# A four-part transformer block: expert rows gated and added into x in DRAM per tile, h split straight from its PSUM banks

### What is the reference?

```python
x = x + L0_xattn(layernorm(x), ctx)        # 16 heads of 16, x is 8 x 512 x 256, ctx 8 x 512 x 128
x = x + L0_ffn(layernorm(x))               # mixture of experts, below
x = x + L1_xattn(layernorm(x), ctx)
x = x + L1_ffn(layernorm(x))               # FP4 gated network, 256 -> 704 -> 256

# L0_ffn: 8 experts, 256 -> 1024 -> 256, the best two of each token
logits = x @ router_w + router_b
gating = softmax(logits where in the top 2, else -1e30)
h = relu(einsum('td,edh->eth', xf, w1) + b1)
y = einsum('eth,ehd->etd', h, w2) + b2
out = einsum('etd,te->td', y, gating)
```

### What does the change do?

- Before the experts, x is stored whole into a DRAM array `x_sum` (beside the router). A row of z carries two more values, the number of its token and its gate, so it is 258 instead of 256 elements; between the two halves of the scatter GpSimd waits for the first half and writes the second gates.
- Per tile of the experts, VectorE's last step makes gate * y + gate * b2 (ScalarE makes gate * b2), and GpSimd issues two indirect stores that add the 128 rows each into `x_sum`. A tile's adds wait for those of the tile before. The store of y and the whole of `moe_combine` are gone; a stage like the first of the kernel loads x from `x_sum` and takes the statistics.
- ScalarE writes relu(h) back into its PSUM bank. VectorE splits two chunks (512 columns) at a time from there. h has four half-filled banks instead of two; the transposed tokens take the free halves of the y banks; the second product follows four chunks behind the first instead of three, and the transposes come after chunk 5 instead of chunk 0.
- The slots are filled beforehand from a block in SBUF whose token numbers point behind x, in six stores from ScalarE's queue, instead of with rows of x from the queue of SyncE.

```diff
-def first_stage(nc, x_sb, shift, rstd, x_in, x_load, ident_load, weights):
+def first_stage(nc, x_sb, shift, rstd, x_in, x_load, turn, plain, weights, tag, nowhere=None):
...
+                if nowhere is not None:
+                    nc.gpsimd.memset(nowhere[:, :, :], 0.0).then_inc(cleared, 1)
+                    pool.wait_ge(cleared, 1)
+                    nc.gpsimd.iota(nowhere[:, :, D], [[P, ST]], base=B * S, channel_multiplier=1,
+                                   allow_small_or_imprecise_dtypes=True).then_inc(cleared, 1)
+                    pool.wait_ge(cleared, 2)
...
-            for dst, src, done in background:
-                sp.dma_start(dst, src).then_inc(done, 16)
...
+                if background and isinstance(b, int):
+                    for dst, src, done in background[0 if first else 2 if last else 1]:
+                        nc.scalar.dma_start(dst, src).then_inc(done, 16)
...
-LAG = 3
+LAG = 4
...
+                for b in range(B):
+                    sp.dma_start(x_sum[b * S:(b + 1) * S, :].rearrange("(t p) d -> p t d", p=P),
+                                 x_sb[:, b * TB:(b + 1) * TB, :]).then_inc(x_kept, 16)
+                sp.wait_ge(x_kept, 16 * B)
...
+                if c == NT:
+                    pool.wait_ge(scattered, 16 * NT)
+                    nc.gpsimd.tensor_copy(first_gate, second_gate[:, :]).then_inc(regated, 1)
+                    pool.wait_ge(regated, 1)
...
-        z = sb("z", [P, ST, D])
+        z = ring("z", [P, ST, ZW])
+        token, gate = ring("token", [P, ST], U32), ring("gate", [P, ST])
         zT_hi, zT_lo = ring("zT_hi", [P, KD, SLOT_TOKENS], F32R), ring("zT_lo", [P, KD, SLOT_TOKENS], F32R)
-        h_raw = sb("h_raw", [P, HC, SLOT_TOKENS])
         h_hi, h_lo = sb("h_hi", [P, HC, SLOT_TOKENS], F32R), sb("h_lo", [P, HC, SLOT_TOKENS], F32R)
+        b2_gated = ring("b2_gated", [P, ST, D])
         y = ring("y", [P, ST, D])
...
-        zT_bank = ctx.enter_context(nc.psum_tensor("e_zT_bank", [P, KD, SLOT_TOKENS], F32))
-        h_bank = [ctx.enter_context(nc.psum_tensor(f"e_h_bank{i}", [P, 512], F32)) for i in range(2)]
-        y_bank = [[ctx.enter_context(nc.psum_tensor(f"e_y_bank{i}{j}", [P, 512], F32)) for j in range(ST)]
-                  for i in range(2)]
+        h_bank = [ctx.enter_context(nc.psum_tensor(f"e_h_bank{i}", [P, 2, 512], F32)) for i in range(2)]
+        y_bank = [ctx.enter_context(nc.psum_tensor(f"e_y_bank{i}", [P, ST, 512], F32)) for i in range(2)]
...
+            return h_bank[c // 2 % 2][:, c % 2, 0:SLOT_TOKENS]
+
+        def zT_bank(r):
+
+            return y_bank[r][:, 0:KD, D:D + SLOT_TOKENS]
...
-            def store(i, r):
-                sp.wait_ge(y_made, i + 1)
-                sp.dma_start(y_rows[bass.ds(i * SLOT_TOKENS, SLOT_TOKENS), :].rearrange("(t p) d -> p t d", p=P),
-                             y[r][:, :, :]).then_inc(y_stored[r], 16)
...
+            def keep(i, half, r):
+
+                pool.wait_ge(z_load[r], half * 16 + 16)
+                reached(pool, y_made, i - 1)
+                pool.sem_inc(past_wait, 1)
+                nc.gpsimd.tensor_copy(token[r][:, :], z[r][:, :, D])
+                nc.gpsimd.tensor_copy(gate[r][:, :], z[r][:, :, D + 1]).then_inc(kept, 1)
+
+            def add_rows(i, r):
+                pool.wait_ge(y_made, i + 1)
+                pool.wait_ge(kept, i + 1)
+                reached(pool, added, i * ST * 16)
+                pool.sem_inc(past_wait, 1)
+                for j in range(ST):
+                    nc.gpsimd.indirect_dma_start(x_sum, bass.IndirectOffsetOnAxis(ap=token[r][:, j:j + 1], axis=0),
+                                                 y[r][:, j, :], None, compute_op=ALU.add).then_inc(added, 16)
+
             def body(i, half, r, first, last):
+                for s in range(1, 2 * PIECES, 2):
+                    if not last:
+                        low_odd(i + 1, 1 - r, s)
+                    if s == 3 and not first:
+                        add_rows(i - 1, 1 - r)
                 if not last:
-                    for s in range(1, 2 * PIECES, 2):
-                        low_odd(i + 1, 1 - r, s)
+                    reached(pool, added, i * ST * 16)
+                    keep(i + 1, half + r, 1 - r)
...
+            def relu(i, half, r, c):
                 n = i * HC + c
                 if c == 0:
-                    act.wait_ge(b_load, 32 * (i + 1))
+                    act.wait_ge(b1_load[r], half * 16 + 16)
                 act.wait_ge(h_full, n + 1)
-                reached(act, h_split, n - (HC - 1))
-                nc.scalar.activation(h_raw[:, c, :], h_bank_of(c), ACT.Relu, bias=b1[r][:, c:c + 1]).then_inc(h_made, 1)
+                nc.scalar.activation(h_bank_of(c), h_bank_of(c), ACT.Relu, bias=b1[r][:, c:c + 1]).then_inc(h_made, 1)
+
+            def gated_bias(i, half, r):
+                act.wait_ge(b2_load[r], half * 16 + 16)
+                act.wait_ge(kept, i + 1)
+                reached(act, y_made, i - 1)
+                for j in range(ST):
+                    last = nc.scalar.activation(b2_gated[r][:, j, :], b2[r][:, :], ACT.Copy, scale=gate[r][:, j:j + 1])
+                last.then_inc(b2_ready, 1)
 
             def body(i, half, r, first, last):
                 for c in range(HC):
-                    relu(i, r, c)
+                    relu(i, half, r, c)
+                    if c == HC - 1:
+                        gated_bias(i, half, r)
                     if not last:
-                        if c == 1:
+                        if c == LAG + 1:
...
             def output(i, half, r):
                 dve.wait_ge(h_used, (i + 1) * HC)
-                reached(dve, y_stored[r], half * 16)
+                dve.wait_ge(b2_ready, i + 1)
+                reached(dve, added, (i - 1) * ST * 16)
                 for j in range(ST):
-                    last = nc.vector.tensor_tensor(y[r][:, j, :], y_bank[r][j][:, 0:D], b2[r][:, :], ALU.add)
+                    last = nc.vector.scalar_tensor_tensor(y[r][:, j, :], y_bank[r][:, j, 0:D], gate[r][:, j:j + 1],
+                                                          b2_gated[r][:, j, :], ALU.mult, ALU.add)
                 last.then_inc(y_made, 1)
 
+            def high_h(i, m):
+                cs = slice(2 * m, 2 * m + 2)
+                dve.wait_ge(h_made, i * HC + (2 * m + 2))
+                reached(dve, h_used, i * HC + (2 * m + 2 - HC))
+                nc.vector.tensor_copy(h_hi[:, cs, :], h_bank[m % 2][:, :, 0:SLOT_TOKENS]).then_inc(h_high, 1)
+
+            def low_h(i, m):
+                cs = slice(2 * m, 2 * m + 2)
+                dve.wait_ge(h_high, i * (HC // 2) + (m + 1))
+                nc.vector.tensor_tensor(h_lo[:, cs, :], h_bank[m % 2][:, :, 0:SLOT_TOKENS], h_hi[:, cs, :].bitcast(F32),
+                                        ALU.subtract).then_inc(h_split, 1)
+
             def body(i, half, r, first, last):
-                for c in range(HC):
-                    n = i * HC + c
-                    dve.wait_ge(h_made, n + 1)
-                    reached(dve, h_used, n - (HC - 1))
-                    nc.vector.tensor_copy(h_hi[:, c, :], h_raw[:, c, :]).then_inc(h_high, 1)
-                    if not last and c % 2 == 1:
-                        low_even(i + 1, 1 - r, c - 1)
-                    if not last and c == 2:
+                for m in range(HC // 2):
+                    high_h(i, m)
+                    low_h(i, m)
+                    if not last:
+                        low_even(i + 1, 1 - r, 2 * m)
+                    if not first and m == 1:
+                        output(i - 1, half - 1 + r, 1 - r)
+                    if not last and m == 2:
                         low_z(i + 1, 1 - r)
...
-                    dve.wait_ge(h_high, n + 1)
-                    nc.vector.tensor_tensor(h_lo[:, c, :], h_raw[:, c, :], h_hi[:, c, :].bitcast(F32),
-                                            ALU.subtract).then_inc(h_split, 1)
-                    if not first and c == LAG:
-                        output(i - 1, half - 1 + r, 1 - r)
 
...
+            def turn(i, half, r):
+                pe.wait_ge(z_load[r], half * 16 + 16)
                 reached(pe, z_split, i)
+                reached(pe, y_made, i - 1)
                 for k in range(KD):
                     for t in range(ST):
-                        last = nc.tensor.transpose(zT_bank[:, k, t * P:(t + 1) * P], z[:, t, k * P:(k + 1) * P], ident)
+                        last = nc.tensor.transpose(zT_bank(r)[:, k, t * P:(t + 1) * P], z[r][:, t, k * P:(k + 1) * P],
+                                                   ident)
...
-                reached(pe, h_made, n - 1)
+                if c % 2 == 0:
+                    reached(pe, h_split, i * (HC // 2) + (c // 2 - 1))
...
-                pe.wait_ge(h_split, i * HC + (c + 1))
+                if c % 2 == 0:
+                    pe.wait_ge(h_split, i * (HC // 2) + (c // 2 + 1))
...
-                    if not last and c == 0:
```

(185 more changed lines are left out.)

25 lines of the change are left out of this document (8 added, 17 removed).

### What did one profiled run look like?

One profiled execution on the slowest core, in us unless ns is written; L12 is line 12 of the kernel. 1 busy time (PEld: TensorE's weight loads), 2 busy tenths in 40 slices (PEclk: granted clock), 3 DMA queues, 4 the chain that ended last, 5 costly groups with the idle time before them and its releaser, 6 DMA issues. The chain is left out here.

```text
span 2385.1 us, 36905 instructions
## 1 busy us (share of the span) xinstructions
PE 1822.1 (76%) x11268; PEld 1241.3 (52%) x11268; DVE 1701.4 (71%) x2988; ACT 1129.9 (47%) x1680; POOL 800.8 (34%) x526
## 2 busy tenths in 40 slices
PE   1688999998670089999999205888999997488886
PEld 1334444443360079999999203344444443477886
DVE  3466667777538089999999644666767774888885
ACT  1255656665410066666666101555666655233322
POOL 2112222221005644444444561111111100366667
PEclk8579999999855589999999655899999999788888
DMA  4833333333002476666775324334333340100000
GB/s 146 246 98 97 103 101 99 87 81 88 1 2 99 158 251 223 219 219 226 228 227 192 89 86 115 94 100 109 95 85 93 85 107 29 48 10 14 13 13 23
DMA packets 164455, 262.32 MB, mean 110 GB/s; under 512 B 19584, under 2 KB 97152, under 8 KB 164224
## 3 DMA queue, kind: packets, MB, share of 16 engines
q1 hardware_dynamic: 158240, 244.63, 34.9%
q0 software_dynamic: 6144, 16.79, 2.2%
HBM read 183.24 MB, written 87.82 MB: 114 GB/s over the span
## 5 line engine op out<-in xcount | busy, mean ns | idle before, releaser
L630 DVE TENSOR_REDUCE mx_l<-side_bank_l 128x1 f32<-128x512 f32 x1024 | 650.1, 684 | 293.0 <-PE side_bank_l L707 293.0
L578 ACT ACTIVATE probs_l<-s_bank_l 128x1024 f32<-128x1024 f32 x512 | 520.0, 1026 | 356.7 <-PE s_bank_l L802 354.1
L707 PE MATMUL side_bank_l<-ks_l,qs_l 48*128 48x512 f32 x1024 | 430.6, 501 | 85.7 <-DMA ks_l<-rowsK_l 67.7
L707 PEld LDWEIGHTS side_bank_l<-ks_l,qs_l 48*128 48x128 f32 x1024 | 179.3, 199 | 432.8 <-DVE mx_l L630 235.4
L802 PE MATMUL s_bank_l<-qs_l,ks_l 49*128 49x512 f32 x1024 | 348.9, 460 | 40.9 <-DMA qs_l<-mrow_l 39.2
L1613 POOL TENSOR_TENSOR e_w_lo<-e_w_raw,e_w_hi 128x512 fp32r<-128x512 f32 x156 | 219.8, 1409 | 274.1 <-ACT e_w_hi L1634 274.0
L760 PE MATMUL o_bank_l<-probs_l,v_ones_l 128*32 128x512 f32 x2048 | 286.9, 634 | 1.3 <-ACT probs_l L578 0.8
L1647 ACT ACTIVATE e_h_raw<-e_h_bank,e_b 128x256 f32<-128x256 f32 x312 | 148.4, 476 | 162.0 <-PE e_h_bank L1715 90.3
L1634 ACT ACTIVATE e_w_hi<-e_w_raw 128x512 fp32r<-128x512 f32 x312 | 194.4, 625 | 56.3 <-DMA e_w_raw<-w_dram 56.3
L1699 DVE TENSOR_TENSOR e_h_lo<-e_h_raw,e_h_hi 128x256 fp32r<-128x256 f32 x312 | 197.8, 634 | 4.2
L1713 PE MATMUL e_y_bank<-e_w_hi,e_h_hi 128*128 128x256 f32 x624 | 184.1, 295 | 10.2 <-DVE e_h_lo L1699 7.2
(11 more groups left out here) (233 smaller groups left out, 3771.7 us busy)
## 6 DMA issues: line engine op xcount, KB each, us to landing
e_w_raw<-w_dram SPq DMA_DIRECT2D x78, 1024.0 KB, 7.2
qs_l<-rowsQ_l SPq DMA_DIRECT2D x128, 192.0 KB, 3.5
ks_l<-rowsK_l SPq DMA_DIRECT2D x128, 192.0 KB, 4.5
rowsK_l<-k_hi_l SPq DMA_DIRECT2D x64, 256.0 KB
rowsQ_l<-q_hi_l SPq DMA_DIRECT2D x64, 256.0 KB
e_z<-z_rows SPq DMA_DIRECT2D x39, 256.0 KB, 2.7
y_rows<-e_y SPq DMA_DIRECT2D x39, 256.0 KB, 3.4
rowsK_l<-k_lo_l SPq DMA_DIRECT2D x32, 256.0 KB
```

What stands on the lines that cost most here:

```text
L578: nc.scalar.activation(probs[:, kt, 2 * pl:2 * pl + 2, :], s_bank[u % 2][:, :, :], ACT.Exp, scale=SCALE).then_inc(exp_done, 1)
L630: nc.vector.tensor_reduce(mx[:, g, at:at + 1], side_bank[bank][:, :], AX_X, ALU.max).then_inc(free["mx"], 1)
L707: nc.tensor.matmul(side_bank[bank][:, :], qs[rows_of, pair, t * P:(t + 1) * P], ks[rows_of, pair, :], start=True, stop=True).then_inc(full ...
```

### How fast was the old version?

| | before |
|---|---|
| median of three runs | 2392.04 us (2391.72 to 2393.24) |
| profiled execution: its time / span | 2386.95 / 2385.1 us |
| busy over the span: PE, DVE, ACT, POOL | 76%, 71%, 47%, 34% |
| experts, 990 to 1180 us of the span: PE, DVE, ACT, POOL busy | 185.39, 188.09, 128.04, 87.27 of 190 us |
| the same stretch: granted TensorE clock, DMA | 1.00, 223 GB/s |
| combine, 1345 to 1440 us: PE, DVE, POOL busy | 6.72, 47.34, 61.08 of 95 us |
| the same stretch: granted TensorE clock, DMA | 0.50, 86 GB/s |
| first 120 us of the kernel: DMA | 196 GB/s |

### What was predicted before the run?

GpSimd's gathers were taken to bound the combine stage, TensorE the experts' tile, with VectorE as full before the change. The sum was 2392 - 52 (combine) - 15 (experts) + 5 (scatter, wider rows) = 2330 us, between 2308 and 2358.

### Faster or slower?

Change in run time: -1.6%.

The kernel after takes 2354.64 us (median of four runs, 2350.12 to 2358.89) against 2392.64 us before: a ratio of 0.9836, 95% interval 0.9821 to 0.9851, 38 us less. The profiled execution took 2350.12 us, with a span of 2348.2 us. The forecast was 2330 us.

What follows compares the result with a forecast made beforehand.

Steps and rivals of the forecast that it cites:

- the main gain: Combine stage, last y to attention 2: some 42 us instead of 94 paced by GpSimd's gathers, 52 us less.
- the term for the experts: Tile of the experts: 11.9 us instead of TensorE's period of 12.29, 0.4 us x 39 = 15 us less.
- The last adds and the change of block: After the last y: last two indirect adds about 6 us, an estimate, and a block change 3 us.
- The load: In place of the gathers: 4.19 MB of x loaded in 19 to 22 us at 196 to 223 GB/s.
- the split of the weights: After the load of x: the split of the weights and the end of the statistics, together about 12 us.
- VectorE falls out as a limit: Experts' tile: VectorE's split of h falls from 9.56 to 5.4 us; TensorE stays, needing about 11.5 us.
- the waits that were taken as small: Experts' tile: in-order waits between ScalarE, VectorE and the banks remain, so 11.9 us expected where TensorE needs about 11.5.
- the old split: Experts, VectorE splitting h: 8 x (568 + 627) ns = 9.56 us a tile, against 5.4 us from PSUM.
- the chain of adds waiting for adds: Experts, way to the other side: adds hold the tile at 14 us, 66 us lost, 2411 us; slower, chance 0.05.
- the wait in the middle of the scatter and the wider rows: Scatter before the experts: a cost of 5 us against the gains.

### Why was the prediction right on the whole and wrong about the experts?

The forecast was 2330 us, between 2308 and 2358; the kernel took 2354.64 us instead of 2392.64. The direction and the main gain were right, the term for the experts had the wrong sign. That the time lies in the range is in part luck: it is 3 us from the upper end, and gains that the forecast did not have, 8.3 us in attention 1 and, in the profiled execution, 5.4 us in the FP4 network, went against the loss in the experts. By a bar of 2% the change of 1.6% counts as the same time; the forecast gave that a chance of 0.02, although its range reached past the bar, at some 2345 us.

**The main cause of the gain.** The combine stage was bound by 64 gathers of GpSimd, started 1.25 us apart. From the last y of the experts to the end of the statistics it took 94.5 us and takes 35.6 us now: 58.9 us less, where 52 were forecast. The terms were right in kind and off in size. The last adds and the change of block were forecast at 6 and 3 us; the last add lands 7.3 us after the last y and the reload begins 5.3 us later, 12.6 in all. The 3 us had no row behind them. With the adds left out the reload began 2.4 us after the last y. The load was forecast at 19 to 22 us from stretches at 196 to 223 GB/s; it ran at 332 GB/s and took 16.1 us together with the statistics that follow its batches. Behind the last batch stand the split of the weights (3.5 us) and the aggregation (4.2 us), where 12 us were forecast.

**The experts: the failed step.** The forecast said that VectorE falls out as a limit, TensorE stays, and the tile shrinks from 12.29 to 11.9 us, 15 us less in all. It grew: 13.14 us against 12.30 in the mean of the tiles between the ends of the stage, 30.8 us more in the stage. The relief of VectorE happened (from 277 to 213 busy us of 280); the step that failed is the waits that were taken as small. The transposed tokens moved into the free halves of the y banks, so the transposes of a tile must wait until VectorE has read the y before out of the bank. VectorE did that behind one more subtraction of weights, and that subtraction takes 1.01 us where a subtraction of GpSimd runs at the same time, against 0.68 us alone. TensorE stood 1.0 us in front of the transposes in every tile of the stretch looked at. With y made ahead of that subtraction, and nothing else changed, the wait fell from 21.2 to 0.4 us in 280 us, the experts from 516.8 to 483.7 us, and the kernel to 2322.62 us. That is more than the whole loss of the experts. What was left of the forecast gain is small, 2.3 us against the kernel before, for a second reason: the tile then took 12.25 us and not 11.9, and TensorE's matmuls start 0.120 us apart where the forecast had 0.115 and the kernel before 0.1164. Of the tile's 12.25 us, 96 x 0.0036 = 0.35 us are this wider spacing; without it the tile would be at the forecast 11.9 us, an estimate from these figures.

**The relief was of a different kind than the sum said.** The forecast priced the old split at the mean durations, 568 and 627 ns for 256 columns, and the new one at 677 ns for 512, and called the difference saved work. But the means were contention, not work: the medians before are 286 and 424 ns, so the bare work was 8 x 0.71 = 5.7 us a tile, as much as the new 5.5 us. In the trace before, of 381 casts and subtractions of h beside which GpSimd ran nothing, none took over 1.25 times its shortest duration; of 243 beside a subtraction of GpSimd, 152 did. What the banks gave is freedom from GpSimd: VectorE's casts from PSUM last 672 to 693 ns in all 156 cases, while casts of the same data from SBUF range from 276 to 1387 ns before, and to 3915 ns once GpSimd also issues the adds (minimum, median, maximum in ns; after, then before):

```profile
L1758 DVE CAST e_h_hi<-e_h_bank x156: 672/691/693, 842.5 to 1349.0; 128x512 fp32r<-128x512 f32 x156
```

```profile
L1693 DVE CAST e_h_hi<-e_h_raw x312: 276/286/1387, 847.8 to 1325.7; 128x256 fp32r<-128x256 f32 x156
```

The Trainium skill, "SBUF — State Buffer", section "SBUF: two separate sides", describes a pair of ports that VectorE and GpSimd share under an exclusive lock, held for a whole instruction; the casts from SBUF that end with GpSimd's work agree with such a lock. In the 3.88 us one VectorE waited through several instructions of GpSimd, not one. By the Trainium skill, "VectorE: DVE Perf Modes", section "Why PSUM operands drop a tier", a source in PSUM costs the faster mode; the trace agrees: a cast of 512 columns takes 0.69 us from PSUM, and 0.41 to 0.42 us from SBUF in the split of the attention's weights after the reload.

**The two halves of the change are not additive.** Time of the experts in us:

| | old path of h | new path of h | new path, y made earlier |
|---|---|---|---|
| y stored plainly | 486.0 | 502.6 | not run |
| rows added in DRAM | 568.5 | 516.8 | 483.7 |

Each half alone made the kernel slower: the adds with the old path of h 2405.62 us (ratio 1.0065), the new path of h with the gathers kept 2404.7 us (ratio 1.0056). Beside the old path the adds and the gating that comes with them cost 82.5 us in the experts, beside the new one 14.2. Of the 14.2 us, 39 x 0.35 = 13.7 are, by an estimate, the wider spacing of the matmuls, which stayed when the adds were left out beside the old path; little is left for the adds themselves. The indirect stores are the cause of the 82.5: with them alone left out the same stage took 486.1 us. It is not the chain of adds waiting for adds, which the prediction named as the way to the other side (GpSimd waited for no landing there). The trace shows GpSimd's longer unbroken work holding VectorE: once a tile a cast or subtraction of h lasts 3.76 to 4.02 us, to the end of two subtractions of weights that have become ready behind the issues, and TensorE waits for the low part of h (37.7 us in 280, against 4.7 before). That the traffic of the adds has a part in it was not separated from their issue.

**The smaller terms.** The router with the wait in the middle of the scatter and the wider rows cost 1.9 us, 5 were forecast. Attention 1 became 8.3 us shorter, which the prediction did not have; in all five kernels with the new fill of the slots it took 633 to 639 us, in the two with the old one 643.5 and 643.7. The new fill reads a small block of SBUF from ScalarE's queue instead of rows of x from DRAM in SyncE's queue; which of the two matters wasn't separated.

**What stays open.** The matmuls start 0.1164 us apart in the kernel before and in the one with the new path of h alone, and 0.120 us apart in every kernel with the gated rows. Moving the buffers by 32 bytes left 0.120, and so did leaving the adds out. No run found the cause.

### What carries over to other kernels?

Before an off-path stage is folded into a busy loop, ask what the engine that issues it shares with the engine on the path: here the adds cost 82 us beside a split of h from SBUF and at most 14 us beside one from PSUM. When a buffer is put into a bank that another result still occupies, the reader of that result comes onto the critical path; its place in the reader's program order is then worth much (here one swap gave 33 us, where the whole end of the combine stage gave 59). Price an instruction by its median and minimum as well as by its mean: here the mean of a cast, 568 ns against a median of 286, was half wait, and moving its operand removed the wait, not the work. Measure a period between the ends of a loop, since the first and last intervals can hold only a part of an iteration.

### What did the runs show of the hardware?

- An indirect add of 128 rows of 1 KB into DRAM keeps GpSimd for 1557 ns in the kernel after (median, at least 1540); before, an indirect gather of as much kept it for 946 ns and a plain indirect store for 960 ns (medians).

```profile
L1660 POOL DMA_INDIRECT x_sum<-e_y,e_token x78: 1540/1557/1706, 861.1 to 1355.8; - x78
```

- A cast of 256 columns from SBUF took 3.88 us while GpSimd went through the rest of an indirect issue and two subtractions without a pause; beside the first issue of a tile none took over 0.62 us; from PSUM no cast was delayed (at most 693 ns for 512 columns).
- Writing relu back into the same PSUM bank took ScalarE 446 ns for 256 columns, 476 ns into SBUF.
- Dense float32r matmuls of 256 columns start 0.1164 or 0.120 us apart at the full granted clock (1.00), for a reason that is open. The Trainium skill, "TensorE: Matmul & The Clock Gate", section "Wait — 56ns, not 53.3ns?", puts the gap at the columns' cycles at 2.4 GHz and some 2.5 ns; by it, an estimate, 0.107 + 0.0025 = 0.109 us, which the mean of no trace here reached.
